# Cross attention's values and sums in one product, divided after a transpose, in a scheduled four-batch kernel

## Chip, cores and metric

One Trainium2 chip, one core. The metric is the device time of one execution in microseconds (us), lower is better. Engines are named as the profile names them: PE (TensorE, matrix products), DVE (VectorE), ACT (ScalarE), POOL (GpSimd), SP (the queue that issues most DMAs).

## What is computed

Four batches of 256 tokens by 256 features pass through four layers: a cross attention to a context with 16 heads of 64 and a feed forward layer (L0), a layer with causal self attention, a cross attention with 16 heads of 8 and a gated feed forward part with two experts (L1), a gated read from a memory (L2), and a layer like the first (L3). The change works in L1's cross attention:

```python
def sdpa(q, k, v, causal):
    scale = 1.0 / np.sqrt(q.shape[-1])
    scores = jnp.einsum('bhqd,bhkd->bhqk', q * scale, k)
    ...
    p = jax.nn.softmax(scores.astype(jnp.float32), axis=-1).astype(q.dtype)
    return jnp.einsum('bhqk,bhkd->bhqd', p, v)
# cross attention of L1: 16 heads of 8, 256 queries, 256 context rows, causal=False;
# its result (256 x 128) is multiplied with cdense_w (128 x 256) and added to x
```

## The kernel before

Batches go through the core in two rounds of two. The two batches of a round sit in slot 0 and slot 1, each with buffers of its own, and run staggered, so that one is in its matrix-heavy parts while the other is in attention. All data stays in the core's memory between layers; weights are loaded while something else is computed.

What order the engines work in is fixed when the program is built. `schedule()` takes a list of steps for each batch (`streams`, `vector_only`), what each step needs (`needs`), and a table of assumed durations, `WORK`, with a few further numbers (`SLACK`, `HELD`, `CHAINS`, `URGENT`). It walks through assumed time, gives each engine its next step, and assigns one of the eight PSUM banks to each product. Only the resulting order and the bank numbers enter the program; each engine then runs its own list in that order and waits on semaphores for what its next step needs. A number in `WORK` that is changed therefore moves steps on all engines, far from the step that it names.

A step is written as kind, phase, batch and number. Phase 1 is L1's self attention, phase 2 its cross attention, phase 5 its gated part, phases 0 and 4 are the attentions of L0 and L3 (kind "x").

For a head of L1's cross attention the steps are these. `scores` (L962) makes the scores with queries on the rows, for four heads that sit in four quarters of the array; DVE takes each row's negative maximum into a spare column of `qc_tmp` (L1551). `again` turns the queries with that column once more, `flipped` (L986) makes the scores with the context on the rows and the maximum already subtracted, and ACT takes the exponential into `probsT` (L1376). `values` (L1046) then has 16 products for four heads: for each of the two halves of the context, and for each head, one with the head's values `vc` and one with columns of ones, which gives the sum of the exponentials. Each product has 32 columns on the stationary side and writes 32 rows of the bank, a quarter of the array each; of the 32 columns of `vc` only 8 are a head's values, the others are zero, so that four steps add up in one bank without overlap. The values stand in the first 256 columns of the bank, the sums in the second 256, at the same rows.

When all four steps of a batch have run, DVE takes the reciprocal of the 128x256 sums (L1606) and multiplies the values with it (L1612); this is already the transposed input that the output product `out` (phase 2, `w_cdense`, L1070) wants. After it come the addition to `x`, the norm (`stats`, `norm`), its transposes `hT` (L1119) and the gated part (`gateup`, `w_gu`; `down`, `w_down`).

The zeros of `vc` are written by POOL (step `zero`, L1430) and the values by DVE (`ksplit`, L1671). In the trace a matrix product of 32-bit numbers stands as two records on PE, so that the 16 products of a step are 32 records; a transpose is one. `q_tok` and `qc_tmp` are the queries of the self and the cross attention with tokens on the rows.

Of the kernel before, what the change touches and what calls it, by code (L numbers as in the profile page):

```python
# [10 lines left out]
ALU = mybir.AluOpType  # L11
# [36 lines left out]
    ("scores", "x"): [("PE", .88), ("DVE", .72)], ("scores", "self"): [("PE", .88), ("DVE", .56)],  # L48
    ("scores", "cross"): [("PE", .85), ("DVE", .56)], "again": [("PE", .288), ("ACT", .45)],
    ("flipped", "self"): [("PE", .92), ("ACT", .42)], ("flipped", "cross"): [("PE", .9), ("ACT", .5)],  # L50
    ("probs", "x"): [("ACT", 1)], ("divide", "x"): [("DVE", .75)], ("probsT", "x"): [("PE", .48), ("any", .55)],
    ("values", "x"): [("PE", 1.85), ("DVE", .7)], ("values", "self"): [("PE", 1.3), ("DVE", 3)],
    ("values", "cross"): [("PE", 1.75), ("DVE", 2.2)], "ctxT": [("PE", .175), ("ACT", .4)], "masks": [("DVE", 1.6)],
    "pos": [("DVE", 2.5)], "rot": [("PE", .7), ("DVE", .3)], "begin": [("POOL", 9)],
    "stats": [("DVE", .88), ("POOL", .72)], "norm": [("DVE", .38)], "kproj": [("PE", .9), ("ACT", .6)],
    "vproj": [("PE", .95), ("ACT", .6)], "qproj": [("PE", 1.76), ("ACT", .6)],
    "ff1": [("PE", 1.76), ("ACT", .65, "gelu")], "qk": [("PE", 3.75)], "rotary": [("DVE", 2.4)],
    "zero": [("POOL", 1.2)], "zeroq": [("POOL", 1.4)], "halves": [("POOL", 1)], "v": [("PE", 1.76), ("ACT", .7)],
    "stackT": [("PE", .624), ("ACT", .6)], "ckv": [("PE", .9)], "ksplit": [("DVE", 2.4)], "cq": [("PE", .9)],
    "qsplit": [("DVE", .78)], "memw": [("PE", .3), ("ACT", .4)], "gmem": [("PE", .9), ("ACT", .4)],  # L60
    "mq": [("PE", .9), ("ACT", .42)], "mdivide": [("DVE", .9)], "mctx": [("PE", .63)],
    "mscores": [("PE", .99), ("DVE", .75), ("ACT", 1.05)], "mprobsT": [("PE", .48), ("ACT", .6)],
    "mvalues": [("PE", .9), ("ACT", .42)], "mgate": [("PE", 1.69), ("DVE", .75), ("ACT", .66, "sigmoid")],
    "fuse": [("DVE", 2.9), ("POOL", .75)], "fused": [("DVE", .45)],
    "gateup": [("PE", 2.8), ("ACT", .42, "silu"), ("DVE", 1.2)], "down": [("PE", 2.4), ("DVE", .43)],
# [75 lines left out]
def needs(st):  # L141
# [61 lines left out]
    elif kind == "values":  # L203
# [4 lines left out]
        if what == "self":  # L208
            n("v", 1, 0)
            n("v", 1, 1)  # L210
        elif what == "cross":
            n("ksplit", 2, 0)
# [350 lines left out]
def fused_layers(  # L563
# [39 lines left out]
    with ExitStack() as ctx:  # L603
# [179 lines left out]
        def bank_of(key):  # L783
            return bank[unit[key][0]]
# [1000 lines left out]
```

## Time and profile before

| | |
|---|---|
| median of 3 runs | 906.2 us (906.15 to 910.28) |
| the profiled execution | 906.99 us, its span 905.0 us |
| PE busy | 864.5 us, 96% of the span |
| DVE busy | 526.5 us, 58% |
| ACT busy | 429.1 us, 47% |
| POOL busy | 64.9 us, 7% |
| granted TensorE clock, mean | 0.989 of full speed |

The span runs from the first to the last instruction; some 2 us of the execution lie around it. Busy times say how long an engine worked, not whether anything waited for it. The first matrix products start at 6.5 us, behind the first loads; the first round's self and cross attention lie between about 140 and 300 us, the second round's between about 585 and 745 us.

### The profile page before, as it was taken

To read this page: it belongs to the slowest core of one execution; us is meant where nothing else is said; L and a number is where in the kernel's file an instruction comes from. 1 tells how busy PE (TensorE), PEld (TensorE's weight loads), DVE (VectorE), ACT (ScalarE), POOL (GpSimd) and SP (SyncE) were. 2 spreads that over 40 slices of the span, in tenths; PEclk is the share of its full clock that TensorE was granted. 3 is DMA by queue.
4 is the path that set the end of the run, shared out by engine and by line. 5 is a ranking of instruction groups with operands and counts; after the bars stand their busy time and mean duration, and the time that the engine had idled before them with its cause. 6 is when DMAs were issued, how large, how long until landed. Compare 5 with 4: busy or idle time off the path is not lost.

```text
span 905.0 us, 16754 instructions
## 1 busy us (share of the span) xinstructions
PE 864.5 (96%) x6150; PEld 650.5 (72%) x6150; DVE 526.5 (58%) x1935; ACT 429.1 (47%) x1073; POOL 64.9 (7%) x105
## 2 busy tenths in 40 slices
PE   6999999989899999999999999999898999999998
PEld 4678767655577887677877776766565788776777
DVE  2957744656554359586356766465556345576761
ACT  3848524232442537666157673332343524567541
POOL 2210010100000000000000100100000000000000
PEclk9999999998999999999999999999889999999999
DMA  8500210500000002002230002113000000020000
GB/s 276 179 1 1 95 44 4 188 2 1 2 1 1 7 1 94 7 9 94 78 117 1 1 1 94 47 56 133 2 1 3 1 1 1 1 94 1 1 1 24
DMA packets 23247, 37.68 MB, mean 42 GB/s; under 512 B 2400, under 2 KB 17328, under 8 KB 23168
## 3 DMA queue, kind: packets, MB, share of 16 engines
q1 hardware_dynamic: 20656, 29.97, 9.9%
q0 software_dynamic: 912, 3.51, 1.1%
q10 hardware_dynamic: 1600, 3.15, 1.0%
q8 instruction: 50, 0.82, 0.4%
q14 instruction: 29, 0.24, 0.1%
HBM read 35.57 MB, written 1.05 MB: 40 GB/s over the span
## 4 chain that ended last, share of the span: by engine, by line
PE 88%; DVE 5%; ACT 3%; issue 2%; DMA 1%; SPq 0%; ACTq 0%; DVEq 0%
PE bank L1057 33%; PE bank L1070 18%; PE bank L962 9%; PE bank L1034 6%; PE bank L1007 6%; PE bank L1046 6%; PE bank L986 3%; PE bank L1079 3%; PE bank L1119 2%; DVE unread L1573 2%; PE bank L1158 1%; DVE qc_tmp L1551 1%; ACT probs L1358 1%; DMA x<-x 1%; PE bank L996 1%
## 5 line engine op out<-in xcount | busy, mean ns | idle before, releaser
L1358 ACT ACTIVATE probs<-masked,negmax 128x256 f32<-128x256 f32 x256 | 127.0, 499 | 38.0 <-DVE negmax L1573 34.0
L1573 DVE CUSTOM_DVE_ANT_0 masked<-bank,media 128x256 f32<-128x256 f32 x256 | 96.0, 421 | 30.7 <-PE bank L962 17.6
L1591 DVE TENSOR_SCALAR probs<-probs,rsum 128x256 f32<-128x256 f32 x256 | 79.8, 354 | 4.6
L1418 POOL TENSOR_TENSOR rstd<-ms,half 128x1 f32<-128x1 f32 (+1 forms) x60 | 34.9, 581 | 609.8 <-DVE ms L1480 424.7
L1376 ACT ACTIVATE probsT<-bank 128x512 f32<-128x512 f32 (+1 forms) x128 | 60.4, 553 | 33.4 <-PE bank L996 19.5
L1057 PE MATMUL bank<-hT,w_gu 128*128 128x256 f32 x320 | 72.5, 382 | 1.4 <-DVE hT L1545 1.4
L1007 PE MATMUL bank<-ident,probs 128*128 128x128 f32 x512 | 71.0, 276 | 1.9 <-ACT ctxT L1265 1.4
L1007 PEld LDWEIGHTS bank<-ident,probs 128*128 128x128 f32 x512 | 57.9, 140 | 20.0 <-issue 14.1
L1057 PEld LDWEIGHTS bank<-hT,w_gu 128*128 128x128 f32 x320 | 60.0, 190 | 12.7 <-issue 2.9
L962 PE MATMUL bank<-kT,qT 64*128 64x256 f32 x512 | 67.2, 394 | 0.0
L1265 ACT ACTIVATE probsT<-bank 128x512 f32<-128x512 f32 x80 | 45.3, 590 | 43.8 <-PE bank L1007 43.8
L1057 PE MATMUL bank<-hT,w_q 128*128 128x256 f32 x256 | 60.8, 383 | 2.3 <-ACT hT L1293 2.3
L1034 PE MATMUL bank<-probsT,v 128*64 128x256 f32 x512 | 61.9, 385 | 0.5 <-issue 0.2
L1057 PE MATMUL bank<-hT,w 128*128 128x256 f32 x256 | 59.5, 382 | 1.4 <-ACT hT L1293 1.4
L1070 PE MATMUL bank<-w,g_act 128*128 128x256 f32 x256 | 58.9, 382 | 0.0
L1070 PE MATMUL bank<-w_o,qT 128*128 128x256 f32 x256 | 58.2, 380 | 0.0
L962 PEld LDWEIGHTS bank<-kT,qT 64*128 64x128 f32 x512 | 45.8, 186 | 16.5 <-issue 9.7
L1057 PEld LDWEIGHTS bank<-hT,w_q 128*128 128x128 f32 x256 | 47.3, 190 | 13.9 <-issue 5.7
L1623 DVE SCALAR_TENSOR_TENSOR x<-bank,gates,x 128x256 f32<-128x256 f32 x32 | 15.5, 484 | 68.7 <-PE bank L1070 68.7
L1057 PEld LDWEIGHTS bank<-hT,w 128*128 128x128 f32 x256 | 47.1, 190 | 8.9 <-ACT hT L1293 2.0
L1070 PEld LDWEIGHTS bank<-w,g_act 128*128 128x128 f32 x256 | 47.6, 190 | 8.1 <-issue 2.2
L1070 PEld LDWEIGHTS bank<-w_o,qT 128*128 128x128 f32 x256 | 47.6, 190 | 6.9 <-issue 1.0
(173 smaller groups left out, 1402.3 us busy)
## 6 DMA issues: line engine op xcount, KB each, us to landing
w<-L_W SPq DMA_DIRECT2D x8, 1024.0 KB, 6.4
w_kv<-L_Wkv SPq DMA_DIRECT2D x6, 512.0 KB, 4.5
w_q<-L_Wq SPq DMA_DIRECT2D x3, 1024.0 KB, 7.3
w_o<-L_Wo SPq DMA_DIRECT2D x3, 1024.0 KB, 5.5
w_gu<-L_v_gate SPq DMA_DIRECT2D x2, 688.0 KB, 4.1
w_gu<-L_l_gate SPq DMA_DIRECT2D x2, 688.0 KB, 5.4
w_gu<-L_v_up SPq DMA_DIRECT2D x2, 688.0 KB, 7.0
w_gu<-L_l_up SPq DMA_DIRECT2D x2, 688.0 KB, 8.5
```

The costliest lines, as they stand in the source:

```text
L962: last = mm(bank_of(key)[:, t * T:t * T + n], q[r:r + rows, j, tok(t)], k[r:r + rows, j, 0:n], start=True, stop=True, tile_position=(r, 0))
L1007: last = tr(bank_of(key)[:, at:at + P], probs[:, m % PROBS, t, k * P:(k + 1) * P], ident[:, :])
L1034: last = mm(O[XD * (a % 2):XD * (a % 2) + XD, T * (a // 2):T * (a // 2) + T], v[s][:, k, hd * XD:(hd + 1) * XD], pt[:, k * T:(k + 1) * T], ...
L1046: last = mm(O[32 * a:32 * a + 32, at + q0:at + T], columns, pt[:, k * T:k * T + T - q0], start=opens and k == 0 and at == 0, stop=closes a ...
L1057: last = mm(bank_of(key)[0:rows, cols], stationary, moving, start=(n == 0), stop=(n == len(terms) - 1))
L1070: last = mm(bank_of(key)[:, 0:D], tiles[:, tok(t)], weights, start=(n == 0), stop=(n == len(terms) - 1))
L1265: return nc.scalar.activation(dst, src, ACT.Copy, scale=scale)
L1358: last = nc.scalar.activation(probs[:, m % PROBS, t, :], masked[:, m % MASKED, t, :], ACT.Exp, bias=negmax[:, m % SMALL, t:t + 1], scale=-1.0,
L1376: nc.scalar.activation(probsT[:, n % PTS, 0:cols], src[:, 0:cols], ACT.Exp, scale=sign).then_inc(free, 1)
L1418: nc.gpsimd.tensor_tensor(rstd[:, s, rows], ms[:, s, rows], half[:, rows], ALU.pow).then_inc(rstd_ready, 1)
L1573: last = nc.vector.tensor_tensor_reduce(out=less, in0=bank_of(step)[:, t * T:t * T + cols], in1=mask, scale=1.0, scalar=BIG, op0=ALU.add, ...
L1591: last = ts(p_t, p_t, rsum[:, m % SMALL, t:t + 1], None, ALU.mult)
```

## The change

Each head of the cross attention now has 16 columns for the values of a pair of heads and 16 for their sums in the same 32-column block: `vc` holds 8 columns of values, 8 columns of ones at the matching place 16 columns on, and zeros at the place of the other head of the pair. One product with `vc` gives values and, on the rows 16 behind them, sums. The products with `ones` fall away, in the cross attention alone. Two steps add up in the first half of the bank, two in the second.

Since values and sums now stand on different rows, they can't be divided there. ACT copies the bank to `h`, a new step `readT` turns it with four transposes so that the queries are on the rows, DVE takes the reciprocal of 32 sums for each query and multiplies twice, a new step `backT` turns the result back with two transposes, and ACT copies it to where `out` reads it. POOL writes ones and zeros into `vc` with four memsets in place of one.

Besides, some thirty of the numbers in `WORK` are other ones, and `SLACK` and `HELD` too, which moves steps of all phases.

```diff
-    ("scores", "x"): [("PE", .88), ("DVE", .72)], ("scores", "self"): [("PE", .88), ("DVE", .56)],
+    ("scores", "x"): [("PE", .616), ("DVE", .792)], ("scores", "self"): [("PE", .8), ("DVE", .56)],
...
-    ("values", "cross"): [("PE", 1.75), ("DVE", 2.2)], "ctxT": [("PE", .175), ("ACT", .4)], "masks": [("DVE", 1.6)],
+    ("values", "cross"): [("PE", .88), ("ACT", .845)], "readT": [("PE", .5), ("DVE", .75)],
+    "backT": [("PE", .25), ("ACT", .52)], "ctxT": [("PE", .25), ("ACT", .4)], "masks": [("DVE", 1.76)],
...
-    main += r("out", 2, 2) + r("hT", 5, 2) + r("gateup", 5, MT) + r("down", 5, 4)
+    main += r("readT", 2, 1) + r("backT", 2, 1) + r("out", 2, 2) + r("hT", 5, 2) + r("gateup", 5, MT) + r("down", 5, 4)
...
-SLACK, HELD = 0.1, 5
+SLACK, HELD = 0.04, 6
...
-                    per, c0, vals = (2, 0, vs[s]) if kind == "self" else (4, 2, vc[s])
-                    for at in (0, T):
+
+                    for at in (0, T) if kind == "self" else (n // 2 * T,):
                         for k in range(TT):
                             q0 = k * P if kind == "self" else 0
                             for a in range(4):
                                 pt = probsT[:, head_no[phase, b, four[a]] % PTS, :]
-                                columns = ones[:, c0 + n % per, :] if at else vals[:, k, head_of(phase, four[a]), :]
+                                if kind == "cross":
+                                    columns = vc[s][:, k, head_of(phase, four[a]), :]
+                                else:
+                                    columns = ones[:, n % 2, :] if at else vs[s][:, k, head_of(phase, four[a]), :]
...
+                elif kind == "readT":
+                    wait_drained(pe, ("O", 2, b, 0))
+                    turn(step, [h[s][:, g, tok(t)] for g in range(2) for t in range(TT)])
+                elif kind == "backT":
+                    wait_drained(pe, ("readT", 2, b, 0))
+                    turn(step, [hT[s][:, 1, 1, tok(t)] for t in range(TT)])
                 elif kind == "out" and phase == 2:
-                    wait_drained(pe, ("O", 2, b, 0))
+                    wait_drained(pe, ("backT", 2, b, 0))
...
+                elif kind == "values":
+
+                    key, _, _ = values_bank(phase, b, i)
+                    act.wait_ge(values_done, nth["PE", step])
+                    copy(h[s][:, :, :], bank_of(key)[:, :].rearrange("p (g q) -> p g q", g=2)).then_inc(drained[unit[key][0]], 1)
+                elif kind == "backT":
+                    copy(hT[s][:, 1, 0, :], src[:, 0:T]).then_inc(free, 1)
...
-                        nc.gpsimd.memset(vc[s][:, :, :, :], 0.0).then_inc(vc_zeroed, 1)
+
+                        pairs = vc[s].rearrange("p t (m c) (u d) -> p (t m) c u d", c=2, u=2)
+                        for c in range(2):
+                            other, own = (slice(CD, 2 * CD), slice(0, CD))[::1 - 2 * c]
+                            nc.gpsimd.memset(pairs[:, :, c, :, other], 0.0)
+                            last = nc.gpsimd.memset(pairs[:, :, c, 1, own], 1.0)
+                        last.then_inc(vc_zeroed, 1)
...
-                            last = tt(hT[s][:, 1, 0, :], O[:, 0:T], rsums, ALU.mult)
...
+                elif kind == "readT":
+
+                    wait_filled(dve, step)
+                    turned = bank_of(step)[:, :].rearrange("p (n u c d) -> p n u c d", n=16, u=2, c=2)
+                    then(nc.vector.reciprocal(crsum[:, s, :, :], turned[:, :, 1, :, 0]))
+                    read = hT[s][:, 1, 1, :].rearrange("p (n g c d) -> p n g c d", n=8, g=2, c=2)
+                    for g in range(2):
+                        eight = slice(8 * g, 8 * g + 8)
+                        last = tt(read[:, :, g, :, :], turned[:, eight, 0, :, :],
+                                  crsum[:, s, eight, :].unsqueeze(3).to_broadcast([P, 8, 2, CD]), ALU.mult)
+                    last.then_inc(drained[unit[step][0]], 1)
...
-                            last = copy(heads[:, :, c, CD * c:CD * c + CD], vals[:, :, c, :])
+                            last = copy(heads[:, :, c, CD * (c % 2):CD * (c % 2) + CD], vals[:, :, c, :])
```

What the new order does on PE is shown at three places of the first round; the second round repeats them. In these lists a row is a run of equal products, and the number behind a name tells the buffer: `hT_81`, `h_80`, `qc_90` and `kc_91` belong to slot 0, `hT_98`, `h_97`, `qc_107` and `kc_108` to slot 1, and so do `vc_93` and `vc_110`, `qc_tmp_130` and `qc_tmp_131`. Line numbers are those of the kernel that each list is from.

The first place is PE from slot 1's last self values (`vs_109`) to its self output (`w_dense`), before:

```order
L1046 MATMUL bank<-probsT,vs_109 32x256 x4
L1046 MATMUL bank<-probsT,vs_109 32x128 x4
L1046 MATMUL bank<-probsT,ones 32x256 x4
L1046 MATMUL bank<-probsT,ones 32x128 x4
L962 MATMUL bank<-kc_91,qc_90 128x256 x8
L1046 MATMUL bank<-probsT,vc_93 32x256 x8
L1046 MATMUL bank<-probsT,ones 32x256 x8
L1070 MATMUL bank<-w_dense,hT_98 128x256 x8
```

and in the changed kernel, on the same engine at the same place:

```order
L1058 MATMUL bank<-probsT,vs_109 32x256 x4
L1058 MATMUL bank<-probsT,vs_109 32x128 x4
L1058 MATMUL bank<-probsT,ones 32x256 x4
L1058 MATMUL bank<-probsT,ones 32x128 x4
L971 MATMUL bank<-kc_91,qc_90 128x256 x8
L1082 MATMUL bank<-w_dense,hT_98 128x256 x4
L1091 MATMUL bank<-ident,qc_tmp_130 128x128 x2
```

A scores step and a cross values step stood between them; now the scores step alone does.

The second place is PE from slot 0's last cross values (`vc_93`) to its norm's transposes (`h_80`) and first `w_gu` products, before:

```order
L1046 MATMUL bank<-probsT,vc_93 32x256 x8
L1046 MATMUL bank<-probsT,ones 32x256 x8
L986 MATMUL bank<-qc_107,kc_108 128x256 x8
L1079 MATMUL bank<-ident,qc_tmp_131 128x128 x2
L986 MATMUL bank<-qc_107,kc_108 128x256 x8
L1070 MATMUL bank<-w_cdense,hT_81 128x256 x2
L1046 MATMUL bank<-probsT,vc_110 32x256 x8
L1046 MATMUL bank<-probsT,ones 32x256 x8
L1046 MATMUL bank<-probsT,vc_110 32x256 x8
L1046 MATMUL bank<-probsT,ones 32x256 x8
L1119 MATMUL bank<-ident,h_80 128x128 x4
```

and in the changed kernel, up to the first of the norm's transposes:

```order
L1058 MATMUL bank<-probsT,vc_93 32x256 x8
L971 MATMUL bank<-kc_108,qc_107 128x256 x8
L1091 MATMUL bank<-ident,h_80 128x128 x4
L1058 MATMUL bank<-probsT,vc_110 32x256 x8
L971 MATMUL bank<-kc_108,qc_107 128x256 x8
L1091 MATMUL bank<-ident,hT_81 128x128 x2
L1091 MATMUL bank<-ident,qc_tmp_131 128x128 x2
L1082 MATMUL bank<-w_cdense,hT_81 128x256 x2
L995 MATMUL bank<-qc_107,kc_108 128x256 x8
L971 MATMUL bank<-kc_108,qc_107 128x256 x8
L1131 MATMUL bank<-ident,h_80 128x128 x2
```

`readT` (`h_80` x4 at L1091) and `backT` (`hT_81` x2) stand between slot 1's steps, and between the output and the norm's transposes a `flipped` and a scores step stand where two cross values steps stood.

The third place is PE around slot 1's cross output (`w_cdense` with `hT_98`), before:

```order
L1046 MATMUL bank<-probsT,vc_110 32x256 x8
L1046 MATMUL bank<-probsT,ones 32x256 x8
L1070 MATMUL bank<-w_down,acts_95 128x256 x11
L1070 MATMUL bank<-w_cdense,hT_98 128x256 x2
L1070 MATMUL bank<-w_down,acts_95 128x256 x11
L1119 MATMUL bank<-ident,x_79 128x128 x2
L1119 MATMUL bank<-ident,h_97 128x128 x4
```

and in the changed kernel:

```order
L1058 MATMUL bank<-probsT,vc_110 32x256 x8
L1069 MATMUL bank<-hT_81,w_gu 128x256 x8
L1091 MATMUL bank<-ident,h_97 128x128 x4
L1069 MATMUL bank<-hT_81,w_gu 128x256 x8
L1091 MATMUL bank<-ident,hT_98 128x128 x2
L1265 MATMUL bank<-hT_81,w_gu 48x256 x8
L1082 MATMUL bank<-w_cdense,hT_98 128x256 x2
L1082 MATMUL bank<-w_down,acts_95 128x256 x5
L1131 MATMUL bank<-ident,h_97 128x128 x2
L1082 MATMUL bank<-w_down,acts_95 128x256 x6
L1131 MATMUL bank<-ident,h_97 128x128 x2
```

The two new steps stand between slot 0's `w_gu` steps, and the norm's transposes have moved from behind `w_down` to between its parts.

## Rows read from the trace of the kernel before

**Rows 1.** The page: engines' busy time, and engines' shares of the chain that ended last.

```profile
PE 864.5 (96%) x6150; PEld 650.5 (72%) x6150; DVE 526.5 (58%) x1935; ACT 429.1 (47%) x1073; POOL 64.9 (7%) x105
...
PE 88%; DVE 5%; ACT 3%; issue 2%; DMA 1%; SPq 0%; ACTq 0%; DVEq 0%
```

**Rows 2.** Stretches: length, busy PE, PEld, DVE, ACT, POOL, then clock, DMA, GB/s.

```profile
185.00:212.00 27.00, 21.43 (x291) 14.76 (x290) 17.09 (x81) 9.25 (x22) 0.00 (x0) 0.98 0.01 2
212.00:256.00 44.00, 39.07 (x477) 24.83 (x476) 26.01 (x57) 17.94 (x38) 3.54 (x6) 0.94 0.01 2
256.00:300.00 44.00, 43.99 (x293) 35.03 (x294) 20.00 (x46) 17.06 (x28) 1.44 (x3) 1.00 0.01 1
300.00:605.00 305.00, 301.36 (x1841) 232.83 (x1840) 184.53 (x731) 162.62 (x431) 19.00 (x28) 1.00 0.12 41
605.00:700.00 95.00, 84.80 (x937) 56.31 (x935) 56.48 (x187) 33.20 (x76) 7.09 (x11) 0.93 0.13 46
```

**Rows 3.** Order of time, PE, one cross values step: start, length, instruction, records.

```profile
233.26 1.07 PE L1046 MATMUL bank<-probsT,vc 128*32 128x256 f32 x16
234.15 1.05 PE L1046 MATMUL bank<-probsT,ones 128*32 128x256 f32 x16
235.12 1.15 PE L962 MATMUL bank<-kc,qc 32*128 32x256 f32 x16
```

**Rows 4.** Order of time, PE, four transposes behind four.

```profile
177.60 0.60 PE L1079 MATMUL bank<-ident,q_tok 128*128 128x128 f32 x4
178.04 0.60 PE L1079 MATMUL bank<-ident,k_tok 128*128 128x128 f32 x4
```

**Rows 5.** Groups by form, DVE's reciprocals: count, busy us, mean ns, idle before.

```profile
L1606 DVE RECIPROCAL h<-bank 128x256 f32<-128x256 f32 x12 | 21.1, 1756 | 27.3 <-PE bank L1046 27.3
...
L1588 DVE RECIPROCAL rsum<-sums 128x2 f32<-128x2 f32 x128 | 20.4, 159 | 9.5 <-ACT probs L1358 9.5
```

**Rows 6.** Order of time, DVE, the product behind a cross reciprocal.

```profile
247.71 0.42 DVE L1612 TENSOR_TENSOR hT<-bank,h 128x256 f32<-128x256 f32 x1
```

**Rows 7.** Groups by form, copies of ACT out of a bank.

```profile
L1265 ACT ACTIVATE probsT<-bank 128x512 f32<-128x512 f32 x80 | 45.3, 590 | 43.8 <-PE bank L1007 43.8
...
L1265 ACT ACTIVATE qc<-bank 128x256 f32<-128x256 f32 x16 | 6.1, 383 | 44.4 <-PE bank L1079 44.1
```

**Rows 8.** Order of time, DVE, slot 1's last self values.

```profile
218.30 1.76 DVE L1606 RECIPROCAL h<-bank 128x256 f32<-128x256 f32 x1 [6.60 <-PE bank L1046]
...
220.55 0.76 DVE L1610 TENSOR_TENSOR hT<-h,expert 128x256 f32<-128x256 f32 x2
```

**Rows 9.** Order of time, PE, slot 1's self output; in brackets the idle time before.

```profile
221.41 3.69 PE L1070 MATMUL bank<-w_dense,hT 128*128 128x256 f32 x16 [0.25 <-issue]
```

**Rows 10.** Order of time, DVE, a gated step's masked copies, and slot 1's norm.

```profile
282.45 0.86 DVE L1692 TENSOR_TENSOR acts<-sg,expert 48x256 f32<-48x256 f32 x2
...
291.63 0.35 DVE L1535 TENSOR_SCALAR h<-x,rstd 128x256 f32<-128x256 f32 x1
```

**Rows 11.** Order of time, PE, around slot 1's cross output.

```profile
283.33 5.02 PE L1070 MATMUL bank<-w_down,acts 128*128 128x256 f32 x22
288.18 1.03 PE L1070 MATMUL bank<-w_cdense,hT 128*128 128x256 f32 x4
289.05 3.19 PE L1070 MATMUL bank<-w_down,acts 128*128 128x256 f32 x14
```

**Rows 12.** Waits of PE: total us, times, longest.

```profile
PE bank L1079 <- DVE q_tok L1573: 9.2, 9, 1.8
...
PE bank L1057 <- ACT hT L1293: 5.5, 6, 1.2
```

**Rows 13.** Stretches of 2 us, PE alone: length, busy, granted clock, DMA, GB/s.

```profile
191.00:193.00 2.00, 0.63 (x13) 1.00 0.00 0
209.00:211.00 2.00, 0.97 (x10) 0.95 0.00 0
211.00:213.00 2.00, 2.00 (x19) 0.50 0.04 8
636.00:638.00 2.00, 0.87 (x10) 0.86 0.00 0
654.00:656.00 2.00, 0.80 (x3) 0.63 0.01 4
```

## What the change does to the time, predicted

> **What bounds the kernel now.** I read the page first, then PE's busy time stretch by stretch, then the order of time on PE and VectorE (DVE) in the self and cross attention, where the change works. The page says PE: busy 864.5 of 905.0 us, and 88% of the chain that ended last is PE's own work [rows 1]. The stretches say where that is not the whole truth. From 256 to 300 us PE pauses for nothing (43.99 of 44). From 185 to 212 it works 21.43 of 27, from 212 to 256 39.07 of 44, and the second round repeats that in 605 to 700: 84.80 of 95 [rows 2]. These are the self and cross attention of two batches side by side, and they hold 20.7 of the 40.5 us that PE idles in all. So a product saved there is worth its time only if it was not itself the cover of some wait. Everything below is added to the profiled execution's own 906.99 us (span 905.0 and 2.0 around it), which lies 0.8 above the median of 906.2.
>
> **Products removed.** A cross values step is 16 products; the trace counts each as two records. Its first half, with `vc`, runs from 233.26 to 234.15, its second, with `ones`, from 234.15 to 235.12 [rows 3]. The halves are alike, 0.89 and 0.97 us, so one half is 0.93. There are 4 steps in each of 4 batches: 16 x 0.93 = 14.9 us less on PE (14.2 to 15.5 by the two halves). The half that stays keeps its form.
>
> **Transposes added.** `readT` is four and `backT` two per batch. Four transposes took from 177.60 to 178.04 [rows 4], 0.11 each: 24 x 0.11 = 2.6 us. A group of four is 0.60 long by itself, 0.15 each, which bounds it at 3.6. I take 2.6, since products stand on both sides. PE's work falls by 12.3.
>
> **Other engines.** VectorE loses a reciprocal of 256 columns (1.756) and a product (0.42) per batch [rows 5, 6] and gets a reciprocal of 32 columns and two products of 128. No row shows 32 columns; it lies between 0.159 (2 columns) and 1.756 (256) [rows 5], in proportion 0.35. The products are at most 0.42 each, so VectorE is relieved by about 1 us a batch, or loses at most 0.4 if the reciprocal cost as much as the long one. ScalarE gets a copy of 512 columns (0.590) and one of 256 (0.383) [rows 7], 3.9 us in all, on an engine that is busy 47%. POOL, busy 7% [rows 1], gets four memsets for one; VectorE's copies into `vc` wait for them, under the three output parts that PE then works on. SP's loads follow the same steps as before. I put all of this at zero.
>
> **The longer chain.** Before, a batch's cross values were ready 1.76 + 0.42 and two handovers of some 0.1 after their last product, 2.3 us. Now it is 0.59 + 0.44 + (0.35 + 2 x 0.29) + 0.22 + 0.38, with four handovers of some 0.15: 3.2 us (I take 0.29 for a product of half the 256 columns that took 0.42). The new order puts a step of scores ahead of `readT`, a values and a scores step ahead of `backT` in slot 0, and a whole `gateup` step ahead of each in slot 1. That covers it. Uncovered it would cost 0.9 a batch, 3.6 in all.
>
> **Waits that the new order makes.** The reset weights move every step. I followed the order of PE, VectorE and ScalarE from the self attention on, with durations of the rows, at the places where PE waits on a long piece of VectorE.
> First, the self output of slot 1 (`w_dense`). VectorE needs 3.0 us for the last self values, from 218.30 to 221.31 [rows 8]. Before, a scores step and a whole cross values step lay under it, and `w_dense` began at 221.41 after 0.25 of idling [rows 9]. Now only the scores step lies there, 1.1: PE waits some 2.1.
> Second, the norm behind the cross output in slot 1. From the end of that output it takes 2.9 us until the first half of `h` is there (289.05 to 291.98) [rows 10, 11]. The old order put eleven `w_down` products under it (4.85 [rows 11]); the new one puts five, 2.2, and then lets the next part wait for the last gated product, which now stands behind the norm on VectorE and whose two masked copies alone take 0.86 [rows 10]: 0.7 + 1.0.
> Third, the same norm in slot 0. It had two cross values steps as cover, and PE waited 0.7 in all. Now two steps of 1.1 cover it, and VectorE has three score reductions ahead of it: 2.6.
> Against that stands relief. Before, PE starved in slot 1's self scores: waits for `q_tok` come to 9.2 us in both rounds, and with waits for `hT` beside them [rows 12] that is about 6 a round. The new order puts the self output and the cross queries of slot 0 between these scores, and I count 3.6.
> Sum of a round: 2.1 - 0.25 + 1.7 + 2.6 - 0.7 - 2.4 = 3.1, so 6 us in both. From both sides: 0 if the shorter VectorE queue takes these waits away, 9 if half of the relief fails too.
>
> **The clock.** The granted clock fell to half, 1.2 in place of 2.4 GHz, three times: after 209 to 211, in which PE worked 0.97 of 2 us, in 636 to 638 (0.87) and in 654 to 656 (0.80); the stretch 191 to 193 (0.63) had no such end [rows 13]. The page's mean of 0.989 over 905 us makes that 10 us of full speed lost, 3.3 a spell. The new order fills slot 1's self scores better and leaves the wait for `w_dense` as sparse as those that ended in a spell. I expect two spells for three: -3.3, with -10 (none) and +16.5 (eight) as ends.
>
> **Sum.** 906.99 - 14.9 + 2.6 + 6 - 3.3 = 897.4. I predict 897 us, 1.1% less.
>
> **Rivals.**
> *The saving was cover.* Six of a round's eight cross steps lie between 212 and 256, where PE already idles for ScalarE's exponentials and VectorE's maxima. If each 0.93 there turns into waiting, only 2 x 2 x 0.93 = 3.7 is left; with 2.6 for transposes, 1 for the waits above and -3.3 for the clock, 906.99 - 3.7 + 2.6 + 1 - 3.3 = 904. For it speaks that PE idles 4.9 in that stretch already; against it that ScalarE (17.94 of 44) and VectorE (26.01 of 44) have room there [rows 2].
> The Trainium skill, Perfetto Trace Analysis, section Identifying the Most-Contended Engine, says that matmul busy time misjudges how near PE is to its limit and that the share of weight loading is the better measure. By it the stretch 212 to 256 is loaded 24.83 of 44, against 35.03 in 256 to 300 where PE never pauses [rows 2]: as an estimate 71%, so that 8.7 of the 12.3 would count and the sum would be 901. The rows bear the rule out only in part, since a stretch without a pause reads 80% by it; it adds to this rival's chance.
> *All of it is gained.* The shorter VectorE work takes the new waits to about 1, and with fewer sparse stretches one spell is left (-6.6): 906.99 - 12.3 + 1 - 6.6 = 889. For it: VectorE holds PE up longest of all engines and gets lighter. Against: the three places above.
> *Slower.* The new order leaves three sparse places a round (the wait for `w_dense`, both norms) and the self scores as a fourth. If each ends in a spell, eight in place of three cost 5 x 3.3 = 16.5: 906.99 - 12.3 + 6 + 16.5 = 917. It ends above the old time by more than 4.5 from seven spells on. For it: three of four such stretches did so before. Against: the places at the norms are broken into waits of about 1 us with products between.
> *The reset harms the rest.* From 300 to 605 PE works 301.36 of 305 [rows 2], so an order can hardly gain there. One percent more idling in the some 730 us outside the self and cross parts is 7: 906.99 - 12.3 + 6 - 3.3 + 7 = 904.
>
> **How the numbers follow.** My forecast (893 to 902): 0.40. All gained (below 893): 0.26. Cover or harm (902 to 911): 0.25. Slower (above 911): 0.09. Half a percent, 4.5 us, is about what a measurement of this kernel can tell from no change, so faster is 0.66, same 0.25, slower 0.09. The range of 884 to 908 leaves out some 0.06 below, where more than the counted waits would have to go, and 0.13 above.
>
> **What would show it.** Cross values steps of eight products in some 0.9 us, and VectorE's long reciprocals down from 12 to 8. A wait of about 2 us on PE ahead of `w_dense` of slot 1 in both rounds, 1 to 2 us ahead of the norm's transposes, and no wait on `readT` or `backT` above 0.5 us. The mean clock at 0.99 or above; four or more half-clock spells would make that term wrong. If PE's work falls by 12 and its idle time in the cross part grows by as much, the first rival holds.

## The result and the profile after

| | before | changed |
|---|---|---|
| median | 907.0 us (906.15 to 910.28) | 882.8 us (881.08 to 884.37) |
| the profiled execution, its span | 905.0 us | 880.7 us |
| granted TensorE clock, mean | 0.989 | 0.998 |

The ratio is 0.9734 (0.9709 to 0.976): 2.7% faster, where 1.1% was predicted, and 882.8 us lies just below the range of 884 to 908. The direction was right, and the size was off by a factor of two and a half.

The page of the changed kernel, busy times and the shares of the chain (before in [rows 1]):

```profile
PE 843.9 (96%) x5918; PEld 644.3 (73%) x5918; DVE 518.2 (59%) x1939; ACT 425.1 (48%) x1077; POOL 64.1 (7%) x117
...
PE 89%; DVE 5%; ACT 2%; issue 2%; DMA 1%; SPq 0%; POOL 0%; ACTq 0%; DVEq 0%
```

PE is busy 20.6 us less (864.5 to 843.9) and idles 3.7 us less (40.5 to 36.8); together that is the 24.3 of the spans. The 20.6 splits again. By the mean clock the old execution lost 905 x 0.011 = 10.0 us of full speed, the new one 881 x 0.002 = 1.8. That is 8.2, and 12.4 are left. That this is so near the 12.3 that the prediction took from PE's work is luck. Counted on the steps themselves, the products less the transposes are some 10 us (0.86 a cross values step, less 3.6 for the transposes). Here they stand in the first round, `readT`, a cross values step, a scores step and `backT`:

```profile
234.94 0.66 PE L1091 MATMUL bank<-ident,h 128*128 128x128 f32 x4
235.53 1.07 PE L1058 MATMUL bank<-probsT,vc 128*32 128x256 f32 x16
236.53 1.15 PE L971 MATMUL bank<-kc,qc 32*128 32x256 f32 x16
237.60 0.44 PE L1091 MATMUL bank<-ident,hT 128*128 128x128 f32 x2
```

From its start to that of the next step a cross values step takes 1.00 us (235.53 to 236.53), where it took 1.86 before (233.26 to 235.12 of [rows 3]). Some 2 us of the fall in busy time are thus something else, which isn't placed. What the prediction lacked most stands in the other two terms, the clock and the waits.

Where the waits went shows in PE's time by stretch. Each round is cut at its first `w_qkv` product, at the start of slot 1's self output (`w_dense`), at slot 0's first `w_gu` and at its first memory product. Before, two rounds (length, PE busy, instructions, clock, DMA, GB/s):

```profile
114.97:221.41 106.44, 98.38 (x908) 0.97 0.15 51
221.41:256.01 34.60, 30.38 (x374) 1.00 0.01 2
256.01:297.27 41.26, 41.26 (x281) 1.00 0.01 2
559.24:666.17 106.93, 99.16 (x900) 0.94 0.15 51
666.17:700.78 34.61, 30.39 (x375) 1.00 0.01 2
700.78:742.03 41.25, 41.25 (x280) 1.00 0.00 1
```

The changed kernel, cut at the same places:

```profile
121.97:208.15 86.18, 81.73 (x803) 1.00 0.18 61
208.15:246.99 38.84, 34.23 (x368) 0.96 0.01 1
246.99:286.49 39.50, 38.06 (x221) 1.00 0.00 1
557.20:642.61 85.41, 80.99 (x798) 1.00 0.19 63
642.61:680.14 37.53, 32.84 (x368) 1.00 0.01 2
680.14:719.64 39.50, 38.05 (x221) 1.00 0.00 1
```

The order has moved work across the cuts, so only the idle time (length less busy) is to be compared: 8.06, 4.22 and 0 us in the first round before, 4.45, 4.61 and 1.44 after. The last two stretches got a little worse, as predicted in direction: by 1.8 together, where 3.6 was said. The first one got better by 3.6 where the prediction saw 0.5. Its core is slot 1's self scores, from the end of their first scores step to the end of the last step before `w_dense`:

```profile
181.28:205.74 24.46, 24.33 (x335) 1.00 0.01 3
615.75:640.20 24.45, 24.32 (x333) 1.00 0.01 2
```

Here PE now works all but 0.13 us; the waits for `k_tok` and `ks` in the list below stand ahead of it. In the list of PE's waits (us, times, longest) the 9.2 us for `q_tok` of [rows 12] have no line any more, and the costliest are:

```profile
PE bank L1091 <- DMA ident<-const_ident: 7.2, 1, 7.2
PE bank L1082 <- issue: 4.8, 2, 2.4
PE bank L1091 <- DVE qc_tmp L1582: 2.6, 4, 0.8
PE bank L1058 <- ACT probsT L1401: 2.5, 6, 0.5
PE bank L995 <- ACT qc L1283: 2.4, 6, 0.5
PE bank L971 <- ACT ks L1283: 1.9, 2, 1.0
PE bank L1091 <- DVE k_tok L1689: 1.9, 2, 0.9
```

The second line is the wait ahead of slot 1's self output, 2.4 us in both rounds. New on VectorE (groups by form: count, busy, mean ns, idle before) are, beside the long reciprocals that are down from 12 to 8 [rows 5]:

```profile
L1636 DVE RECIPROCAL h<-bank 128x256 f32<-128x256 f32 x8 | 14.0, 1751 | 8.5 <-PE bank L1058 8.5
...
L1649 DVE TENSOR_TENSOR hT<-bank,crsum 128x128 f32<-128x128 f32 x8 | 2.0, 286 | 0.1
...
L1645 DVE RECIPROCAL crsum<-bank 128x32 f32<-128x32 f32 x4 | 1.4, 350 | 0.0
```

### The profile page after: what moved, and what is told of

Same layout as the page of the kernel before. It is cut to its first block, busy times and chain, and to the rows that moved or that the text cites. A ratio compares the mean times of both kernels' runs of the same rounds, so it can differ in the third digit from the quotient of the medians.

```text
span 880.7 us, 16318 instructions
## 1 busy us (share of the span) xinstructions
PE 843.9 (96%) x5918; PEld 644.3 (73%) x5918; DVE 518.2 (59%) x1939; ACT 425.1 (48%) x1077; POOL 64.1 (7%) x117
## 4 chain that ended last, share of the span: by engine, by line
PE 89%; DVE 5%; ACT 2%; issue 2%; DMA 1%; SPq 0%; POOL 0%; ACTq 0%; DVEq 0%
PE bank L1069 34%; PE bank L1082 18%; PE bank L971 10%; PE bank L1043 7%; PE bank L1016 7%; PE bank L1058 4%; PE bank L1091 3%; PE bank L995 3%; PE bank L1131 2%; PE bank L1170 1%; ACT probsT L1401 1%; DVE qc_tmp L1582 1%; DMA x<-x 1%; PE bank L1005 1%; PE bank L1265 1%
## 5 line engine op out<-in xcount | busy, mean ns | idle before, releaser
L1016 PEld LDWEIGHTS bank<-ident,probs 128*128 128x128 f32 x512 | 57.8, 140 | 18.3 <-issue 12.4
L1043 PEld LDWEIGHTS bank<-probsT,v 128*64 128x64 f32 x512 | 35.7, 136 | 21.1 <-issue 6.8
```

The source lines that it names most:

```text
L1016: last = tr(bank_of(key)[:, at:at + P], probs[:, m % PROBS, t, k * P:(k + 1) * P], ident[:, :])
L1043: last = mm(O[XD * (a % 2):XD * (a % 2) + XD, T * (a // 2):T * (a // 2) + T], v[s][:, k, hd * XD:(hd + 1) * XD], pt[:, k * T:(k + 1) * T], ...
```

## Experiments

The question after the result was which of three things the missing 14.6 us came from: the merged products, the new order, or the clock. The theory held first (A) was that products and order simply add, 12.3 and some 12, with the clock in the second. The rivals: the order helps only with the shorter steps (B); in the old order part of the products was the cover of waits, so that only the new order lets them count (C).

Where two runs are compared, it is by their ratios to the kernel before, times 907. Each ratio is known to some 0.3%, so a difference of two to some 3 to 4 us; where less is said, it rests on a place in the traces, or on executions of one kernel that had different clocks.

### The order alone

```diff
 (the kernel before)
-    ("scores", "x"): [("PE", .88), ("DVE", .72)], ...
+    ("scores", "x"): [("PE", .616), ("DVE", .792)], ...
...
-SLACK, HELD = 0.1, 5
+SLACK, HELD = 0.04, 6
```

> The kernel before with the numbers of WORK, SLACK and HELD of the changed one, and its cross attention as it was (sums by products with ones, division on 128x256). On PE the self attention runs word for word in the changed kernel's order. Theory A (the saving of products and the new order add up: of the 24 us, 12.3 are products and some 12 are order, in them 8 of clock): 907 - 12 = 895 us, 893 to 898, mean clock 0.995 or more, PE's waits on q_tok under 1 us in all. Theory B (the shorter cross step and VectorE's lighter division took the waits away, the order alone does little): 904 to 908.

901.3 us, ratio 0.9933 (0.9911 to 0.9956), between both theories, and the clock was a miss: 0.985 to 0.989 in nine executions, no better than the kernel before with 0.979 to 0.991. So the order alone is worth some 6 us even without a better clock. PE's waits for `q_tok` are gone here too. But in this order the output of slot 0's cross attention is followed by one scores step alone, and PE waits 1.54 us for the norm behind it. Stretches of 2 us of PE there (length, busy, instructions, clock, DMA, GB/s):

```profile
244.00:246.00 2.00, 0.41 (x2) 0.94 0.00 0
246.00:248.00 2.00, 1.40 (x7) 0.50 0.00 0
248.00:250.00 2.00, 2.00 (x15) 0.50 0.00 0
250.00:252.00 2.00, 2.00 (x8) 0.50 0.00 0
```

Behind the wait, which is followed by two smaller ones, the clock falls from 2.4 to 1.2 GHz, and `w_gu` products that wait for nothing run at half speed: eight products take 6.29 us where they take 3.7 at full clock. What the order gained in the self scores it lost in part here.

### The merged products alone, in the old order

```diff
 (the changed kernel)
-    ("scores", "x"): [("PE", .616), ("DVE", .792)], ...
+    ("scores", "x"): [("PE", .88), ("DVE", .72)], ...
...
-SLACK, HELD = 0.04, 6
+SLACK, HELD = 0.1, 5
```

The entries of the cross values, `readT` and `backT` stay.

> The changed kernel with the old numbers of WORK, SLACK and HELD, but for the entries of the cross values and the two new steps. On PE the self attention runs in the old order. Theory A: 907 - 12.3 = 895 us, 893 to 897, three half-clock spells as before, mean clock 0.988 to 0.991. Theory B: 883 to 889. Theory C (in the old order half the saved products were the cover of waits, and only the new order lets the saving count): 899 to 903.

896.0 us, ratio 0.9885 (0.9853 to 0.9916): 10.4 us, near theory A, far from B. The clock was above what A said, 0.994 in the profile and 0.992 in most executions, so a part of the 10.4 is likely clock. One row shows where products were cover: ahead of slot 1's self output the cross values step has lost half of its products, and the wait of 0.25 [rows 9] has become 1.09, in the second round 1.11.

```profile
216.64 1.07 PE L1058 MATMUL bank<-probsT,vc 128*32 128x256 f32 x16
218.80 1.53 PE L1082 MATMUL bank<-w_dense,hT 128*128 128x256 f32 x6 [1.09 <-issue]
```

### Each cross product twice

```diff
-                        for k in range(TT):
+                        for r, k in [(r, k) for r in range(1 if kind == "self" else 2) for k in range(TT)]:
...
-                                          start=opens and k == 0 and at == 0, stop=closes and k == TT - 1 and at == T,
+                                          start=opens and k == 0 and at == 0 and r == 0, stop=closes and k == TT - 1 and at == T and (kind == "self" or r == 1),
```

> The changed kernel, in its own order, with each of the 128 cross products run twice into the same sum, so that values and sums both double and their quotient stays. 128 products at 0.116 us (0.93 for eight) are 14.9 us of PE's work put back. Theory A: 882.8 + 14.9 = 897.7 us, 896 to 899.5. Theory C turned round (some of it falls into waits that are there: PE idles about 8 us a round in the cross part of the changed kernel, so a half is hidden): 888 to 893.

895.1 us, ratio 0.9871 (0.9841 to 0.9901): 12.4 to 13.4 us above the changed kernel (against its two ratios, 0.9734 and 0.9723), just below the range of theory A and far from its rival. The 14.9 was too much: a cross values step takes 1.86 us in this run and 1.00 in the changed kernel, so that 0.86 x 16 = 13.8 us were put in. In the new order a product thus costs nearly all of its own time; what hides there is about 1 us, less than these runs can tell from nothing.

### The kernel before with its waits filled

```diff
 def again(phase, b, j):
...
+    if phase == 1 and s:
+        wait_free(pe, ("again", phase, b, j))
+        for _ in range((12, 6, 2, 4)[j]):
+            tr(bank_of(("again", phase, b, j))[:, 0:P], ident[:, :], ident[:, :])
     for hd in range(4 * j, 4 * j + 4):
         wait_drained(pe, ("scores", phase, b, hd))
```

> The kernel before with transposes of the identity, whose results are overwritten, put into PE's waits in slot 1's self attention ahead of the four turns of q_tok: 12, 6, 2 and 4 of them at 0.11 us, so 2.6 us a round, all shorter than the waits of 1.80, 0.95, 0.41 and 0.74 that they stand in. Nothing else is changed. If the half-clock spells come from these sparse stretches, they go: mean clock 0.997 or more and 907 - 8 = 899 us, 896 to 901, by 8 to 10 us of clock. If the spells have another cause, the clock stays at 0.989 and the time at 906 to 909.

900.5 us, ratio 0.9924 (0.9896 to 0.9951), with a mean clock of 1.000 in the profile and 0.997 to 1.000 in all: work that nobody needs, in time in which PE waited, makes the kernel 0.8% faster. The spells at half clock do come from the sparse stretch. Their price is 6.9 us, though, not the 10.0 that the mean clock counts. Two readings without the ratio agree. In the traces, from the first `w_qkv` product to slot 0's first `w_gu`, the two rounds are 2.66 and 3.72 us shorter (141.04 to 138.38, 141.54 to 137.82), 6.4 in all. And the kernel before itself, in 34 executions with clocks from 0.979 to 0.991, is longer by 0.66 us for each us of full speed that its clock lost; that line, carried on to a full clock as an estimate, ends at 899 us, so the transposes themselves cost little.

A reason is that with the clock full, PE reaches VectorE's results earlier and waits for some of them instead. The trace of the kernel before shows both: the second wait for `q_tok` in slot 1 is 0.95 us in the first round, at full clock (at 195.65), and 0.22 in the second, under a spell (at 639.35). The Trainium skill, TensorE: Matmul & The Clock Gate, section Terms, prices a spell as its time times the missing part of the clock, half of it here. That is the 10.0; the trace agrees for the clock that is lost, and the measured time differs: about two thirds of it are paid.

### The other three corners with their waits filled

Order old or new and products as before or merged make four kernels, the corners of a square; the kernel before is filled already. The same filler as a function, `fill`, in the order alone:

```diff
+def fill(key, n, at=0):
+    wait_free(pe, key)
+    for _ in range(n):
+        tr(bank_of(key)[:, at:at + P], ident[:, :], ident[:, :])
...
 elif kind == "out" and phase == 1:
     if i == 0:
+        if s:
+            fill(half_key(step), 16)
         for g in range(2):
             wait_drained(pe, ("O", 1, b, g))
...
+    if phase == 5 and not s:
+        fill(key, (10, 2)[i], i * P)
...
+    if phase == 2 and not s and j == 3:
+        fill(("again", phase, b, j), 5)
```

> The new order alone (as in the run on the order alone) with transposes of the identity in its longest waits: 16 ahead of slot 1's self output (wait 2.41), 10 and 2 ahead of slot 0's norm transposes (1.54, 0.42), 5 ahead of one turn of the cross queries (0.87). Theory A (saved products and new order add up once the clock is full): its 12.6 us of lost clock lie mostly under w_gu products that wait for nothing, so nearly all of it comes back: 901.3 - 11 = 890 us, 888 to 893, clock 0.996 or more; the order by itself is then worth 900.4 - 890 = 10 us against the filled kernel before. Theory B (the order is worth something only together with the shorter cross steps): 896 to 900.

898.7 us, ratio 0.9899 (0.987 to 0.9929): in the range of theory B, but no test of it, since the clock stayed at 0.992 to 0.996. The waits that had been filled here were down to half a microsecond or less, and a spell stood at the same place as before:

```profile
242.00:244.00 2.00, 1.79 (x20) 1.00 0.00 0
244.00:246.00 2.00, 1.38 (x8) 1.00 0.00 0
246.00:248.00 2.00, 1.16 (x14) 1.00 0.00 0
248.00:250.00 2.00, 2.00 (x12) 0.56 0.00 0
```

No single wait between 242 and 248 is above 0.47 us; the clock fell behind five such waits in a row. The Trainium skill, TensorE: Matmul & The Clock Gate, section A second HAM failure mode: psum-queue depth-cycling, tells of a kernel whose clock swings because PE idles in small pieces between its groups of products; the trace agrees, with waits of 0.21 to 0.47. So the small ones were filled as well, ahead of slot 1's first turns and scores, at the norm, and behind it:

```diff
+    elif phase == 2 and s and j == 1:
+        fill(("again", phase, b, j), 2)
...
+    if phase == 2 and s and j == 1:
+        fill(("flipped", phase, b, hd), 3)
...
-    fill(key, (10, 2)[i], i * P)
+    fill(key, (12, 4)[i], i * P)
...
+    if phase == 1 and s and i == 0:
+        fill(("scores", phase, b, i), 6)
...
+    if s and i == 2:
+        fill(step, 6)
```

> The new order alone once more, with transposes of the identity also in the small waits that stood ahead of its remaining spells: 6 and 6 ahead of slot 1's first turns and scores of the self attention, 12 and 4 ahead of slot 0's norm transposes, 2 and 3 ahead of the next turn and flipped scores. Its clock was 0.992 with the long waits alone filled. Theory D (at full clock the order by itself brings some 8 us, and the merge brings 12 behind it, but only 8.5 in the old order, as measured): clock 0.998 or more and 891 to 894 us. Theory B (without the merge the order brings next to nothing): 897 to 900.

892.8 us, ratio 0.9849 (0.9823 to 0.9874), clock 1.000 in the profile and 0.998 or more in all: theory D, and against B.

The merged products alone, filled as the kernel before was, and ahead of slot 1's self output:

```diff
+    if phase == 1 and s:
+        fill(("again", phase, b, j), (12, 6, 2, 4)[j])
...
+        if s:
+            fill(half_key(step), 7)
```

> The merged products alone in the old order, with 12, 6, 2 and 4 transposes of the identity in slot 1's waits for q_tok and 7 ahead of its self output (wait 1.09). Theory A: 900.4 - 12.3 = 888 us, 886.5 to 890, clock 0.997 or more. Theory C (in the old order the cross products were in part the cover of waits, above all ahead of the self output): 892 to 896.

891.9 us, ratio 0.9823 (0.9793 to 0.9852), clock 0.998 to 1.000, between the two theories, at the edge of C.

The changed kernel once more, as it is:

> The changed kernel unchanged, beside the others on one chip. 882 to 884 us, clock 0.996 to 1.000; with both filled kernels it closes the square: if order and merging add up at full clock, it stands near 900.4 - 10 - 12 = 878 to 881.

882.7 us, ratio 0.9723 (0.969 to 0.9755). And filled in its longest wait:

```diff
+        if s:
+            fill(half_key(step), 16)
```

> The changed kernel with 16 transposes of the identity in its longest wait, ahead of slot 1's self output (2.41 us). Behind that wait a half-clock spell stood in two of the profiles. Theory: the spell goes, clock 0.998 or more, 882.7 - 1.2 = 881.5 us (880.5 to 882.3), the fourth corner of the square at full clock. If the spells have little weight here because VectorE is the bound behind that wait: 882.3 to 883.5.

882.9 us, ratio 0.9733 (0.9709 to 0.9757), clock 1.000. By the number that is the second theory, but a full clock is worth something here too. Of the ten executions of the changed kernel without filling, the five at a clock of 1.000 took 881.0 to 882.8 us and the four at 0.996 took 884.2 to 885.7: some 3.5 us, all of the clock that these four lost (0.004 x 881). The trace of the changed kernel shows it at one place. From slot 1's `w_dense` to slot 0's first `w_gu` its first round, with a spell, took 38.84 us, and its second, without one, 37.53. In the filled run the first round is 1.37 us shorter from the first `w_qkv` to that `w_gu` (125.02 to 123.65), and the second is unchanged at 122.94. But the profiled execution of that run came to the first `w_qkv` 2.11 us later (124.08 for 121.97), ahead of everything that was added, and this hides the gain. Why it came later isn't known.

With that the square is closed, all four at a clock of 0.997 to 1.000:

| ratio to the kernel before | old order | new order |
|---|---|---|
| products as before | 0.9924 | 0.9849 |
| products merged | 0.9823 | 0.9733 |

At full clock the order by itself brings 6.8 us (0.0075 x 907), merging by itself 9.2, and both 17.3. That is nearly their sum of 16.0, the more so as each is uncertain by 3 to 4. B falls: the order is worth something without the merge. C has a small part: merging brings 9.2 in the old order and 10.5 in the new one, which the uncertainty doesn't separate. The traces of the four runs do: from the first `w_qkv` to the first memory product, both rounds together, merging saves 8.2 us in the old order and 10.9 in the new one, and the row above, with 0.84 more of waiting in a round, shows one place where the old order loses some. The rest up to 24.2 us is the clock, 6.9 by these ratios. Since the changed kernel, unfilled and at 1.000, mostly took 881.1 us, its own spells still cost it some 1.5 us in the median; taken so, the clock is nearer 5.5 and the other two together nearer 19.

### What bounds the wait ahead of the self output

The longest wait that is left, 2.41 us in both rounds, is VectorE's division of slot 1's last self values. It was split into token halves, and the self output's products sorted so that those that need nothing of it come first:

```diff
-    then(nc.vector.reciprocal(rsums, O[:, T:2 * T]))
-    then(tt(divided, O[:, 0:T], rsums, ALU.mult))
+    for cols in (slice(0, P), slice(P, T)) if i // 2 else (slice(0, T),):
+        then(nc.vector.reciprocal(rsums[:, cols], O[:, T + cols.start:T + cols.stop]))
+        then(tt(divided[:, cols], O[:, cols], rsums[:, cols], ALU.mult))
...
+        if i // 2 and cols.start == 0:
+            last.then_inc(self_half[s], 1)
```

> The changed kernel with VectorE's division of the last self values in two halves of 128 tokens, and the self output's products sorted so that those of the first eight heads come first and each token half waits for its own half of the division. The wait of 2.41 us ahead of slot 1's self output should fall to about 0.5, since two products need nothing of the last division and the first half is there after 1.6 us instead of 3.0. The next turn of cross queries then waits for VectorE's reductions, so some 1.1 us a round is left: 882.8 - 2.2 = 880.6 us, 879 to 882, less up to 1 more where the half-clock spell behind that wait goes. If that wait were covered by a later one anyway (the reductions): 882 to 884.

884.0 us, ratio 0.9736 (0.9707 to 0.9765): nothing gained, the second of the two outcomes that were put down. PE around the place, in the second round:

```profile
638.84 2.36 PE L1246 MATMUL bank<-w_dense,hT 128*128 128x256 f32 x8
642.60 0.41 PE L1092 MATMUL bank<-ident,qc_tmp 128*128 128x128 f32 x2 [1.40 <-DVE qc_tmp L1592]
642.84 1.89 PE L1246 MATMUL bank<-w_dense,hT 128*128 128x256 f32 x8
645.35 0.41 PE L1092 MATMUL bank<-ident,qc_tmp 128*128 128x128 f32 x2 [0.61 <-DVE qc_tmp L1592]
```

The wait ahead of `w_dense` is gone, and 1.40 and 0.61 stand ahead of the next two turns, behind the score reductions that VectorE does after the division. Split, the division is slower as well (0.94 and 0.95 us for the halves of a 1.75 reciprocal). From the last scores step to the first flipped scores it is 7.93 us. The last run takes VectorE's work itself away. It leaves out the reciprocal and puts a copy in its place, so its output is another one, and only its time is of use:

```diff
-    then(nc.vector.reciprocal(rsums, O[:, T:2 * T]))
+    if s and i // 2:
+        then(copy(rsums, O[:, T:2 * T]))
+    else:
+        then(nc.vector.reciprocal(rsums, O[:, T:2 * T]))
```

> The changed kernel with the reciprocal of slot 1's last self values (1.75 us on VectorE) left out: a copy (some 0.4 us) stands in its place, so that the values are multiplied with the sums themselves. Splitting that division took the wait ahead of the self output away, and the time didn't fall, since PE then waited for VectorE's score reductions. Theory D (VectorE's queue as a whole is the bound in that stretch): 1.35 us a round less work on it gives 1.2 to 1.4 us a round, 882.7 - 2.6 = 880 us (879 to 881.3). If the stretch is bound by something else: 882 to 883.5.

880.6 us, ratio 0.971 (0.9684 to 0.9736), as theory D said, 2.1 us below the filled one; that alone would not be told from none. The place itself shows it:

```profile
637.84 1.15 PE L971 MATMUL bank<-kc,qc 32*128 32x256 f32 x16
640.06 1.97 PE L1082 MATMUL bank<-w_dense,hT 128*128 128x256 f32 x8 [1.08 <-issue]
...
644.12 2.01 PE L995 MATMUL bank<-qc,kc 32*128 32x256 f32 x32
```

From the last scores step to the first flipped scores it is 6.28 us, in the changed kernel 7.62 (639.05 to 646.67 of its second round): 1.34 less, as much as was taken from VectorE (1.75 to 0.41). Together with the run before, in which the wait moved and the time stayed, this says that VectorE's queue as a whole is the bound between these steps, and not the one wait. None of these kernels beats the changed one with the same computation.

## Why the prediction was right in direction and wrong in size

Its sum had three terms, products, waits and clock, and the square gives each its size, to some 3 to 4 us (changed kernel against before, the clock taken first, then the order, then the merge):

| term | predicted | measured |
|---|---|---|
| products less transposes | -12.3 | -10.5 |
| waits that the new order makes | +6 | -6.8 |
| clock | -3.3 | -6.9 |
| sum | -9.6 | -24.2 |

- **Products removed, transposes added.** Right in its mechanism, and 2 us too large. The half step that stays was taken at 0.93 and takes 1.00 by itself, so a step saves 0.86 and the sixteen 13.8, not 14.9. The transposes were taken at 0.11 each, between other products: they take 0.59 and 0.44 us in slot 0 and 0.44 and 0.31 in slot 1 (from their start to that of the next product, slot 0's `backT` by its own length), 3.6 in all, the bound that the prediction named. That is 10.2 in place of 12.3, and the new order finds it in the time (10.5). In the old order 1.7 more are lost as waiting ahead of the self output, as the first rival said of such places, and the time finds 9.2. The estimate from the Trainium skill (Perfetto Trace Analysis, Identifying the Most-Contended Engine), by the share of weight loads, was 8.7; the trace agrees in size with the 9.2 of the old order and less with the 10.5 of the new one, and no run shows weight loading as the cause.
- **Other engines, the longer chain.** Right: 0.350 us for the small reciprocal (0.35 said), 0.286 for a half product (0.29), and neither `readT` nor `backT` has a line among PE's waits.
- **Waits that the new order makes.** This is the step that failed, some 12.8 of the 14.6 us: +6 was said, -6.8 measured. Two of its places came out: the self output waits 2.41 (2.1 said), and slot 1's norm costs 1.44 in the third stretch (1.7). Two did not. The relief was the larger miss: it was put at 2.4 a round, with 3.6 of slot 1's waits left. None of those is left in the self scores; 1.9 stand ahead of them (`k_tok` and `ks`). The 1.27 for `q_tok` at 165.77 went too; it stood in slot 0's own self scores, and the prediction's 9.2 held two such waits, one a round, and read them all as slot 1's. The idle time of the first stretch fell by 3.6, although it holds the new 2.41. And slot 0's norm was to wait 2.6: no wait stands ahead of its transposes, only 0.44 ahead of the first `w_gu`. The two steps that were to cover it with 1.1 each took 3.36 (239.76 to 243.12):

```profile
239.76 1.30 PE L995 MATMUL bank<-qc,kc 32*128 32x256 f32 x15
...
240.95 2.24 PE L971 MATMUL bank<-kc,qc 32*128 32x256 f32 x14
243.12 0.44 PE L1131 MATMUL bank<-ident,h 128*128 128x128 f32 x2
```

  The scores step took over 2 us instead of 1.1; PE's weight loads sat idle for 0.7 us in it, waiting for banks that ScalarE's exponentials still held. Nearly all of that wait is counted as busy time, and it partly hides the norm. Over a round the three stretches idle 1.8 and 1.4 us less than before, 3.2 in all, where 6 more were predicted. A further 1.9 lie in the last stretch, from slot 0's memory read to the end: 161.06 us where it took 162.97. It comes with the order: the order alone, filled, takes 161.13 there and the merge alone, filled, 162.94. The prediction had left the parts outside the attention out, or counted them as harm. What is left of the 6.8 isn't located.
- **The clock.** Right in its cause and sign, short in size: 3.3 for one spell less was said. A full clock is worth 6.9 to the kernel before; the changed kernel still loses some 1.5 in the median to spells of its own, so that 5.5 to 6.9 is the term. The wait for `w_dense` did bring a spell in one round of the profile (0.50 in 208 to 210) and none in the other; the profile of the changed kernel run once more has it in the first round as well, and another behind slot 1's first scores in the second. The end of the range with none left, -10, was near the truth for the trace and 3 us too much for the time.
- **The rivals.** "All of it is gained", at 889, was the nearest: the waits fall, the clock recovers. But not for the whole reason that it gave: it had the waits fall by VectorE's shorter work, but the order alone, with the long division, has no wait for `q_tok` left either; and its waits were still put at plus 1. "Slower" had its mechanism shown elsewhere, but not its sum: in the order without the merge a norm does bring a spell, as it said, and yet that kernel's clock was no worse than before and its time shorter.
- **The range.** Its lower end of 884 is about what the sum gives with the waits at 0 and the clock at -10 (884.7). A bound below 0 for the waits was missing: the text said that the new order fills the sparse stretch, and then let the waits of the sum fall no lower than 0.

## What to carry to other kernels

When a change moves the order, list the idle time of the whole stretch first, and ask of each old wait whether it can survive, with the same care as the new waits are looked for; relief that is only guessed at can be larger than all new waits together. Price a half-clock spell by the time and not by the clock alone: executions of one kernel that had different clocks give the price without a new run, and here it was two thirds of the lost clock in one kernel and all of it in the other. A filled run that isn't faster doesn't show that the spell was free; look at the place in its trace. A wait that stands ahead of one step may only be the place where another engine's full queue shows; shorten the queue, not the wait.

## What the runs showed of the hardware

- Transposes of a constant in PE's waits kept the granted clock at 1.000 where it was 0.989 in the profiles, and made the kernel 0.8% faster (0.9924, 0.9896 to 0.9951).
- One microsecond of full speed lost to the clock cost 0.66 us in the kernel before (34 executions, clocks of 0.979 to 0.991) and about 1 us in the changed one (881.0 to 882.8 us at 1.000, 884.2 to 885.7 at 0.996).
- The clock also fell without any long wait: after 242 to 248 us with five waits of 0.21 to 0.47 and PE busy 4.33 of 6 us.
- VectorE's reciprocal out of a bank goes with its columns: 0.350 us for 32, 0.94 for 128, 1.751 for 256, some 6.3 ns a column, against 0.29 and 0.42 for products of 128 and 256.
- A matrix step that waits for its bank in the middle shows as busy: 2.24 us for 14 records, where 16 take 1.15 elsewhere.
